# Scatter-adding expert results into two DRAM sums in turn, joined by accumulating DMAs

**Trace summary.** The page is one execution under the profiler, slowest core; times in us unless marked ns, Lnnn a source line. Parts: engine busy times, 40 slices in busy tenths (PEclk is TensorE's granted clock), DMA queues, the critical chain, the costliest instruction groups (busy, mean ns, idle before and its releaser), DMA issues. The chain is left out here.

```text
span 805.4 us, 15704 instructions
## 1 busy us (share of the span) xinstructions
PE 699.9 (87%) x4617; PEld 496.5 (62%) x4617; DVE 570.1 (71%) x1605; ACT 525.5 (65%) x1078; POOL 445.6 (55%) x646
## 2 busy tenths in 40 slices
PE   4699999999999999999997888899999799799910
PEld 1465665555655556556564666788888688688810
DVE  2777778777787787767772566758778588687656
ACT  1277757667676667676766877257888577688704
POOL 5265646655656556564545775233676667677510
PEclk8799999999999999999999899899999899999965
DMA  3513214225242051421602700444577476656243
GB/s 96 112 34 76 49 42 131 62 56 123 52 124 66 20 157 36 123 63 32 146 2 82 245 2 0 171 173 119 140 197 192 119 198 152 188 147 195 24 114 105
DMA packets 52901, 83.84 MB, mean 104 GB/s; under 512 B 10560, under 2 KB 35008, under 8 KB 47840
## 3 DMA queue, kind: packets, MB, share of 16 engines
q1 hardware_dynamic: 42624, 75.17, 31.7%
q0 software_dynamic: 10208, 7.85, 6.5%
HBM read 51.51 MB, written 18.90 MB: 87 GB/s over the span
## 5 line engine op out<-in xcount | busy, mean ns | idle before, releaser
L626 ACT ACTIVATE pexp<-ps 128x512 f32<-128x512 f32 (+1 forms) x384 | 192.2, 527 | 110.8 <-PE ps L733 109.3
L851 DVE TENSOR_REDUCE rmax<-ps 128x2 f32<-128x256 f32 (+3 forms) x256 | 206.6, 819 | 68.1 <-PE ps L713 49.4
L603 POOL TENSOR_SCALAR_AFFINE_SELECT pexp<-pexp 128x256 f32<-128x256 f32 x256 | 98.3, 408 | 155.4 <-ACT pexp L626 149.4
L733 PE MATMUL ps<-qk,km 128*128 128x512 f32 (+3 forms) x512 | 165.6, 368 | 2.1 <-ACT pexp L626 2.1
L733 PEld LDWEIGHTS ps<-qk,km 128*128 128x128 f32 x512 | 90.3, 190 | 80.7 <-ACT pexp L626 59.8
L1142 POOL DMA_INDIRECT accd<-early_sb,idx x58 | 94.1, 1623 | 62.2 <-DVE early_sb L1605 30.8
L1595 DVE TENSOR_TENSOR hl<-h,hh 128x256 fp32r<-128x256 f32 (+1 forms) x180 | 90.3, 517 | 35.6 <-ACT hh L1221 33.1
L747 PE MATMUL ps<-pexp,vaug 128*32 128x512 f32 (+3 forms) x1024 | 94.8, 444 | 3.1 <-POOL pexp L603 3.0
L1132 POOL DMA_INDIRECT xg<-xd,idx x58 | 59.8, 1032 | 47.8 <-DVE idx L1570 31.6
L720 PE MATMUL ps<-km,qk 128*128 128x512 f32 (+1 forms) x256 | 85.2, 414 | 0.0
L713 PE MATMUL ps<-km,qk 128*128 128x256 f32 (+1 forms) x128 | 55.0, 430 | 0.0
(11 more groups left out here) (239 smaller groups left out, 1632.6 us busy)
## 6 DMA issues: line engine op xcount, KB each, us to landing
w_more<-wd SPq DMA_DIRECT2D x15, 1026.5 KB, 5.8
w_own<-wd SPq DMA_DIRECT2D x14, 1026.5 KB, 5.5
qk<-den SPq DMA_DIRECT2D x96, 128.0 KB, 2.4
wd<-w_own SPq DMA_DIRECT2D x8, 1024.0 KB, 6.5
w_stage<-w SPq DMA_DIRECT2D x18, 256.0 KB, 6.1
dense_w<-wd SPq DMA_DIRECT2D x2, 1026.5 KB, 6.2
xq<-xT SPq DMA_DIRECT2D x8, 256.0 KB, 3.2
xv<-xT SPq DMA_DIRECT2D x8, 256.0 KB, 3.3
```

What stands on the lines that cost most here:

```text
L603: nc.gpsimd.affine_select(out=blk, in_=blk, compare_op=ALU.is_ge, fill=0.0, base=0, pattern=[[0, 2], [1, P]], channel_multiplier=-1).then_ ...
L626: nc.scalar.activation(pexp[:, g % 2, u, first:first + width], ps[:, 3 + k, 0:width], ACT.Exp, scale=SCALE).then_inc(b_exp, 1)
L733: last = nc.tensor.matmul(ps[:, 3 + k, at:at + S - P * i], km[:, g, u, P * i:P * (i + 1)], qk[:, g, P * i:S], start=(at == 0), stop=True, ...
L851: nc.vector.tensor_reduce(rmax[:, g % 2, i, 2 * jp:2 * jp + 2], scores, AX.X, ALU.max).then_inc(a_max, 1)
```

**Old kernel.**

| what | value |
|---|---|
| time, median of 3 runs | 807.31 us (805.75 to 812.24) |
| profiled execution, its own time / its span | 807.18 us / 805.4 us |
| PE, DVE, ACT, POOL busy | 87%, 71%, 65%, 55% |
| scatter `accd<-early_sb,idx` on POOL (L1142) | 58, mean 1623 ns |
| gather `xg<-xd,idx` on POOL (L1132) | 58, mean 1032 ns |
| scatter, issue to landing | 3.0 / 4.3 / 5.8 us (min / median / max) |
| PE busy, 540 to 606 us | 62.64 of 66 us |
| PE busy, 606 to 636 us | 22.83 of 30 us |
| PE busy, 677 to 704 us | 22.27 of 27 us |

**Computes.**

```python
scores = softmax(xf @ gate_weight.T).T            # 8 experts x 4096 tokens
vals, idx = top_k(scores.reshape(-1), 2 * 4096)
eidx, tidx = idx // 4096, idx % 4096
gate = zeros((8, 4096)).at[eidx, tidx].add(vals)
h = gelu(einsum('sd,edf->esf', xf, W1) + b1[:, None, :])
y = einsum('esf,efd->esd', h, W2) + b2[:, None, :]
out = einsum('es,esd->sd', gate, y) + shared_expert(xf)
x = layernorm(x + out)
```

**Change tried.** Scatter-adds of even tiles go to `accd`, those of odd tiles to a second DRAM memory `acce`, each waiting for the tile two before it. `yg` has four blocks instead of two, the gathered rows `xg` eight instead of four, and the ranks and indices of tile 4 + i are made in job i, whatever kind of job it is. POOL issues a tile's adds before the fetch of a later tile. At the end POOL adds `acce` and then `accd` to `ysh` by DMAs that accumulate in SBUF, blocks 0 to 5 first; VectorE's adds and SP's reads are gone. Some small tensors now share memory with others to make room.

```diff
+ROWS_AHEAD = 8
+YGS = 4
...
-        xg = sb("xg", [P, AHEAD, KC, XROW])
+        xg = sb("xg", [P, ROWS_AHEAD, KC, XROW])
...
-        yg = early_sb[:, 0:2 * W].rearrange("p (b c d) -> p b c d", b=2, c=KC)
+        yg = early_sb[:, 0:YGS * W].rearrange("p (b c d) -> p b c d", b=YGS, c=KC)
...
-            for b in range(NB):
-                sp.dma_start(by_row(accd)[:, NC * b:NC * (b + 1), :], zeros[:, :, 0:D]).then_inc(pad_out, 16)
-            sp.dma_start(accd[TOK:ROWS, :].rearrange("(c p) d -> p c d", p=P), zeros[:, 0:KC, 0:D]).then_inc(pad_out, 16)
+            for sums in (accd, acce):
+                for b in range(NB):
+                    sp.dma_start(by_row(sums)[:, NC * b:NC * (b + 1), :], zeros[:, :, 0:D]).then_inc(pad_out, 16)
+                sp.dma_start(sums[TOK:ROWS, :].rearrange("(c p) d -> p c d", p=P), zeros[:, 0:KC, 0:D]).then_inc(pad_out, 16)
...
-            sp.wait_ge(added, 16 * KC * NQ)
-            for b in range(NB):
-                cols = slice(NC * b, NC * (b + 1))
-                sp.wait_ge(up2, NF * (ORDER.index((ND - 1, b)) + 1))
-                sp.dma_start(back[:, cols, :].bitcast(F32), by_row(accd)[:, cols, :]).then_inc(fin_in[b], 16)
...
             def fetch_rows(q):
 
                 pool.wait_ge(idx_done, q + 1)
-                if q >= AHEAD:
-                    pool.wait_ge(gate_done, q - AHEAD + 1)
+                if q >= ROWS_AHEAD:
+                    pool.wait_ge(gate_done, q - ROWS_AHEAD + 1)
                 for k in range(KC):
                     nc.gpsimd.indirect_dma_start(
-                        out=xg[:, q % AHEAD, k, :], out_offset=None, in_=xd,
-                        in_offset=bass.IndirectOffsetOnAxis(ap=idx[:, q, k:k + 1], axis=0)).then_inc(xg_in[q % AHEAD], 16)
+                        out=xg[:, q % ROWS_AHEAD, k, :], out_offset=None, in_=xd,
+                        in_offset=bass.IndirectOffsetOnAxis(ap=idx[:, q, k:k + 1], axis=0)).then_inc(xg_in[q % ROWS_AHEAD], 16)
 
             def add_rows(q):
 
                 pool.wait_ge(out_done, job_of[q] + 1)
-                if q > 0:
-                    pool.wait_ge(added, 16 * KC * q)
+                if q > 1:
+                    pool.wait_ge(added[q % 2], 16 * KC * (q // 2))
                 for k in range(KC):
                     nc.gpsimd.indirect_dma_start(
-                        out=accd, out_offset=bass.IndirectOffsetOnAxis(ap=idx[:, q, k:k + 1], axis=0),
-                        in_=yg[:, q % 2, k, :], in_offset=None, compute_op=ALU.add).then_inc(added, 16)
+                        out=(accd, acce)[q % 2], out_offset=bass.IndirectOffsetOnAxis(ap=idx[:, q, k:k + 1], axis=0),
+                        in_=yg[:, q % YGS, k, :], in_offset=None, compute_op=ALU.add).then_inc(added[q % 2], 16)
 
             pool.wait_ge(xd_out, 32 * NB)
-            pool.wait_ge(pad_out, 16 * (NB + 2))
-            for q in range(AHEAD):
+            pool.wait_ge(pad_out, 16 * (2 * NB + 3))
+            for q in range(ROWS_AHEAD):
                 fetch_rows(q)
             for q in range(NQ):
-                if q + AHEAD < NQ:
-                    fetch_rows(q + AHEAD)
                 add_rows(q)
+                if q + ROWS_AHEAD < NQ:
+                    fetch_rows(q + ROWS_AHEAD)
+
+            def sum_odd(b):
+
+                cols = slice(NC * b, NC * (b + 1))
+                pool.wait_ge(out_done, ORDER.index((ND - 1, b)) + 1)
+                nc.gpsimd.dma_start(fin[:, cols, :], by_row(acce)[:, cols, :], accum_op=ALU.add).then_inc(fin_in[b], 16)
+
+            def sum_even(b):
+
+                cols = slice(NC * b, NC * (b + 1))
+                pool.wait_ge(fin_in[b], 16)
+                nc.gpsimd.dma_start(fin[:, cols, :], by_row(accd)[:, cols, :], accum_op=ALU.add).then_inc(fin_in[b], 16)
+
+            early = [b for d, b in ORDER[:-2] if d == ND - 1]
+            last = [b for _, b in ORDER[-2:]]
+            pool.wait_ge(added[1], 16 * KC * (NQ // 2))
+            for b in early:
+                sum_odd(b)
+            pool.wait_ge(added[0], 16 * KC * (NQ - NQ // 2))
+            for b in early:
+                sum_even(b)
+            for b in last:
+                sum_odd(b)
+            for b in last:
+                sum_even(b)
...
-                if (q := tile_at(i)) is not None and q + AHEAD < NQ:
-                    ranks(q + AHEAD)
+                if AHEAD + i < NQ:
+                    ranks(AHEAD + i)
...
-                    if k > 1:
-                        dve.wait_ge(added, 16 * KC * (k - 1))
-                    nc.vector.tensor_tensor(yg[:, k % 2, :, :], pe_ps[:, 5, 0:W].rearrange("p (c d) -> p c d", d=D),
+                    if k >= YGS:
+                        dve.wait_ge(added[k % 2], 16 * KC * ((k - YGS) // 2 + 1))
+                    nc.vector.tensor_tensor(yg[:, k % YGS, :, :], pe_ps[:, 5, 0:W].rearrange("p (c d) -> p c d", d=D),
...
-                q = tile_at(i)
-                further = q is not None and q + AHEAD < NQ
+                further = AHEAD + i < NQ
                 if further:
-                    steps_of(q + AHEAD)
+                    steps_of(AHEAD + i)
...
-                    indices(q + AHEAD)
+                    indices(AHEAD + i)
...
-                    dve.wait_ge(fin_in[b], 16)
-                    cols = slice(NC * b, NC * (b + 1))
-                    nc.vector.tensor_tensor(fin[:, cols, :], fin[:, cols, :], back[:, cols, :].bitcast(F32), ALU.add)
-                    dve.drain()
+                    dve.wait_ge(fin_in[b], 32)
```

More of the change, by code:

```diff
@@ L194, in moe_layer @@
         wd = nc.dram_tensor("wd", (NE * P, WROW), F32, kind="Internal").ap()
-        accd = nc.dram_tensor("accd", (ROWS, D), F32, kind="Internal").ap()
+        accd, acce = (nc.dram_tensor(n, (ROWS, D), F32, kind="Internal").ap() for n in ("accd", "acce"))
         oT = sb("oT", [P, NG, S])
@@ L922, in experts @@
 def experts(nc, kept):
-    names = ("early_sb oT table w_stage w_in w_own w_split w_out b_out wd xd xd_out accd xn n_done lg_fin steps id_sb b1_sb b2_sb x1h x1l score ps "
+    names = ("early_sb oT table w_stage w_in w_own w_split w_out b_out wd xd xd_out accd acce xn n_done lg_fin steps id_sb b1_sb b2_sb x1h x1l score ps "
              "x1l_done tail out")
-    (early_sb, oT, table, w_stage, w_in, w_own, w_split, w_out, b_out, wd, xd, xd_out, accd, xn, n_done, lg_fin, steps, id_sb, b1_sb, b2_sb, x1h,
+    (early_sb, oT, table, w_stage, w_in, w_own, w_split, w_out, b_out, wd, xd, xd_out, accd, acce, xn, n_done, lg_fin, steps, id_sb, b1_sb, b2_sb, x1h,
      x1l, score, pe_ps, x1l_done, tail, out) = (kept[name] for name in names.split())
@@ L965, in experts @@
         dense_gate = sb("dense_gate", [P, ND, NCH])
-        over = sb("over", [P, NE, NE])
-        filled = sb("filled", [P, NE, TOK // W])
+        over = hit[:, 2, 0:NE * NE].rearrange("p (e n) -> p e n", n=NE)
+        filled = hit[:, 1, 0:NE * (TOK // W)].rearrange("p (e n) -> p e n", n=TOK // W)
         passed = sb("passed", [P, NQ, NE])
@@ L975, in experts @@
         junk = h[:, 0:4, :].rearrange("p (b x) s -> p b (x s)", b=2)
-        below_rank = sb("below_rank", [P, KC, P])
+        below_rank = hit[:, 0, :].rearrange("p (k n) -> p k n", n=P)
         begin, grow, mine, less = (sb(n, [P, 2]) for n in ("begin", "grow", "mine", "less"))
@@ L993, in experts @@
         yt = oT[:, 0:2, :]
-        yg = early_sb[:, 0:2 * W].rearrange("p (b c d) -> p b c d", b=2, c=KC)
+        yg = early_sb[:, 0:YGS * W].rearrange("p (b c d) -> p b c d", b=YGS, c=KC)
         fin = ysh[:].rearrange("p (c d) -> p c d", d=D)
[L996 to L1000, removed]
+        bst2 = h[:, 0, 0:6 * NCH].rearrange("p (c k) -> p c k", k=6)
+        bag2 = h[:, 0, 6 * NCH:8 * NCH].rearrange("p (c k) -> p c k", k=2)
+        nw2 = h[:, 0, 8 * NCH:12 * NCH].rearrange("p (k c) -> p k c", k=4)
+        shift2 = h[:, 0, 12 * NCH:13 * NCH]
         tab_in, built, pad_out = sem("tab_in"), sem("built"), sem("pad_out")
@@ L1010, in experts @@
         step_done, g_done, idx_done = sem("step_done"), sem("g_done"), sem("idx_done")
-        xg_in = [sem(f"xg_in{b}") for b in range(AHEAD)]
+        xg_in = [sem(f"xg_in{b}") for b in range(ROWS_AHEAD)]
         wt_in = [sem(f"wt_in{b}") for b in range(AHEAD)]
@@ L1014, in experts @@
         up2, gelu2, hl2, down2 = sem("up2"), sem("gelu2"), sem("hl2"), sem("down2")
-        yt_done, tout_done, out_done, added = sem("yt_done"), sem("tout_done"), sem("out_done"), sem("added")
+        yt_done, tout_done, out_done = sem("yt_done"), sem("tout_done"), sem("out_done")
+        added = [sem("added_even"), sem("added_odd")]
         fin_in = [sem(f"fin_in{b}") for b in range(NB)]
@@ L1332, in rows_in @@
             def rows_in(q):
-                pe.wait_ge(xg_in[q % AHEAD], 16 * KC * (q // AHEAD + 1))
+                pe.wait_ge(xg_in[q % ROWS_AHEAD], 16 * KC * (q // ROWS_AHEAD + 1))
                 if q > 0:
@@ L1338, in rows_in @@
                 for k in range(KC):
```

(12 more changed lines are left out.)

**Outcome.** New time over old: 0.9888, so faster.

The changed kernel takes 799.85 us (median of 4 runs, 798.46 to 801.43); the kernel before, in runs beside it, 809.75 us (805.75 to 812.24). The ratio is 0.9888, 95% interval 0.9850 to 0.9926: 1.1% faster. That it is faster is clear; whether by more than 1% is not. All ratios leave out executions over 1.5% above the fastest of their kernel, and so does the time of the kernel before that stands beside the fifth experiment. The profiled execution took 801.43 us, with a span of 799.7 us; that of before took 807.18 us, with a span of 805.4 us.

The account below looks back on a forecast made before the run. It took TensorE to set the pace where the change acts, with rounds losing time to scatter landings. From 807.3 us, minus 12 (jobs) and 2 (tail) gave 793, plus a little back for dearer transfers: 795 us, range 786 to 806.

Parts of the forecast that it names:

- a little given back for transfers dearer than gathers: In the tail: accumulating transfers may cost more than gathers, moving the forecast from 793 to 795 us.
- The first term: In the jobs: waiting only for the scatter two tiles back, four result blocks and eight token buffers save 12 us.
- the second: In the tail: 16 accumulating transfers by POOL replace VectorE's wait and adds, saving 2 us.
- a part of the change that was put at nothing: In the jobs: ranks and indices move to earlier jobs at the same count, with no cost counted.
- The losses that the forecast went by: Pairs of three- and two-tile rounds should take 33.7 us but took 41.7 and 38.0, losing about 8.0 and 4.3.
- POOL needs 6.5 us a tile while a three-tile round leaves 6.2: In three-tile rounds: POOL's scatters, gathers and gaps need 6.5 us a tile, more than the 6.2 us left.
- the landing, taken as 3 us: In the tail: the last accumulating transfer is issued some 16 us after the jobs' end and lands at 19.
- The way to slower: In the tail: each accumulating transfer takes 3 us, the tail grows 24 us against 12 saved, total about 819 us.

Follow-up runs that it names:

- the fifth experiment: Changed kernel with two blocks of results, four token buffers and the old order of ranks, indices and fetches: 797.75 us against 808.1 before, ratio 0.9880 (0.9783 to 0.9976).

**Why the prediction came true in time and direction, and where its steps missed.**

The prediction gave 795 us, range 786 to 806, and a gain of 14 us from two terms: 12 us in the jobs (the stretch in which the experts' rounds run) and 2 us in the tail behind them, with a little given back for transfers dearer than gathers. The kernel took 799.85 us, 9 to 10 us less than before. The first term held; the second did not come, and a part of the change that was put at nothing cost some 2 us.

**Main cause: a scatter no longer waits for the landing of the one before.** The step held in mechanism and in size. With the second sum as the only change to the jobs (two blocks of results, four buffers of tokens, the old order of indices; the tail that joins the sums comes with it), the kernel took 797.75 us, ratio 0.988, and in the traces the jobs took 212.2 us where they had taken 223.7: 11.5 us, forecast 12. POOL had stood 17.3 us for landings; with two sums it stands 1 to 3 us. The two other parts were run alone, with one sum: four blocks of results gave 810.14 us (ratio 1.0001), eight buffers of tokens with earlier indices 808.35 us (ratio 1.0041). With both but one sum, the kernel took 813.08 us (ratio 1.0068).

The losses that the forecast went by were a little too large. It took a third tile in a round for 4.0 us, so that 8.0 and 4.3 us were lost in the two pairs of rounds that stalled. With the second sum alone a three-tile round without a stall takes 19.4 us beside 14.8 for two tiles, so a tile is worth 4.6 us, a pair 34.2, and the losses were 7.5 and 3.8: together 11.3 us, and the jobs got 11.5 back.

**What the prediction credited too widely.** It put the 12 us down to all three parts together: waiting only for the scatter two tiles back, four blocks, eight buffers. Only the first carries it. With two blocks instead of four the changed kernel took 799.50 us, as with four. The buffers around a queue that is too slow on average only choose who waits: VectorE before a block of results (13.5 us in the kernel before), TensorE for late gathers (up to 4.8 us at a time, with four blocks and one sum), or the tail for the last scatter (26.5 us in the trace, with four blocks, eight buffers and one sum). The forecast also argued that POOL needs 6.5 us a tile while a three-tile round leaves 6.2. That is no cause by itself: POOL has the same work with two sums, and the three-tile round of 19.4 us leaves 6.5 us a tile. It does say that POOL has no time to spare there, so that a wait for a landing puts it behind.

**A step that failed: earlier indices cost nothing, since their count is the same.** A round in which the indices of three tiles are made instead of two takes 15.77 us instead of 14.86, and one with none 13.2. That nearly cancels over the rounds, but two tiles' indices are now made in the first two jobs. Two kernels with two sums whose clock behaved alike before the jobs were compared: the changed one with VectorE adding the sums in the tail, and the one with the old order of indices and four buffers of tokens. They had their first dense result at 548.87 and 545.54 us, and their last at 760.14 and 757.71: 3.3 us lost at the start, 2.4 in the end. These are single traces. In the timed runs the part costs less than they can tell (ratio 0.9880 with the second sum alone, 0.9880 for the changed kernel with two blocks). This part, needed for the eight buffers, buys nothing.

**A term that was mis-sized: the tail.** Forecast: the 16 transfers that add both sums to the result issued 1.3 us apart, the last issued 16 us after the jobs end and landing at 19, statistics done at 26 where they had been done at 27.4, written as -2 us. The spacing was right for most: blocks reach VectorE at 771.81, 773.10 and 774.42. But the last transfer was issued at 781.13, 17.0 us after the jobs' end, the last block came at 786.45 - 764.1 = 22.3 us, and the statistics were done at 27.8. The step that failed is the landing, taken as 3 us: the last transfer took 5.3 us, and before it POOL had stood 6.4 us for a transfer of the other sum that was issued behind six more and took 8.18 us to land. From the last block's arrival to the end of the statistics both kernels take 5.4 us, so a landing at 19 would have meant 24.4, not 26: that slip hid part of the miss. The tail is 35.6 us after and 35.1 before: +0.5.

**The sum of the traces.** Jobs -11.5, earlier indices +2.4, tail +0.5 gives -8.6 us, near the ratio of the timed runs (0.9888 of 809 is -9.1); that the two lie so close is partly luck, since single executions of one kernel differ by 3 us and more. The profiled pair differs by only 5.7 us: the changed kernel's execution had the granted clock at its lower level for about 10 us at the end of attention, where that of before had it at the upper one, and the last softmax behind that stretch came 3.1 us later. The forecast was 12.3 us, from 807.3 to 795. What is missing is mainly the indices. The tail's missing gain hardly shows in the time, by luck: the 2 us given back for dearer transfers, which at 1.3 us apart were not dearer, happened to be as large as the 2 us that the tail was to save.

**The way to slower,** 3 us for each accumulating transfer, did not come: they arrived 1.3 us apart. Left open: why a scatter of 64 KB sometimes takes 6 to 9 us to land in the rounds, where weights are loaded too, and 3.2 us at their end. No run took the weight loads away.

**What to carry to other kernels.**

When an in-order queue issues a transfer, waits for it to land and only then issues the next, first give the transfers a second place to go; here more buffers on either side only moved the stall to another engine or to the end. Before adding a part to a change, run it alone: here one of three parts carried all of the gain, and one cost 2.4 us in the traces. Joining two sums in SBUF by accumulating DMAs cost as much as reading one back and adding it on VectorE (tails of 35.6 and 35.1 us). To issue the first sum of the last two blocks ahead of the second sums of the others, so that it does not queue behind them, was not tried.

**What the runs showed of the hardware.**

- 256 KB transfers from DRAM that accumulate in SBUF, issued back to back by POOL, arrive 1.3 us apart, about 200 GB/s, and behind one another: one issued behind six others landed 8.18 us later, the very last, with one other of them on its way, 5.3 us. The Trainium skill ("DMA: Bandwidth & Descriptors", "SWDGE vs HWDGE vs iDMA") says that only one software queue is allocated; the even spacing and the late landing of the one behind six agree with it.
- A scatter that accumulates in DRAM costs POOL 1.6 us of its time for 128 rows of 512 bytes, a gather of as many 1.0 to 1.1 us. In the chain of waits of before it lands 3.2 us after its start at the end, behind the last gather (741.77) and the last load of weights (737.67), and up to 8.90 us in the rounds.
- The granted clock fell to its lower level for 0, 3.5 or about 10 us in the same stretch of attention. TensorE had been idle 1.66 us there before the long fall, and 1.67 us in the kernel before, where the clock did not fall in the stretch. Single traces that differ by 3 us can differ for this alone.
